# Two transformer-block layers in one kernel: weight roundings moved ahead of a body's second probabilities, and the first two bodies' value products released by their own banks

## The chip, the cores and the metric

The kernel runs on one core of a Trainium2 chip. The metric is the device time of one execution in microseconds, as the median of several executions. The five engines work in parallel, each through its own list of instructions in order, and are held together by semaphores alone: TensorE (PE, matrix products), VectorE (DVE), ScalarE (ACT), GpSimd (POOL) and SyncE (SP, which here only starts transfers). Matrix products write into eight banks of PSUM; only DVE and ACT read these banks.

## The reference, cut to what matters

The input is x of 32 x 64 tokens with 512 channels, and a context of the same shape. Layer one is cross attention with 32 query heads that share 8 key/value heads of 128 channels, layer two a routed feed-forward part:

```python
q = rope(layernorm(x) @ Wq)              # 32 heads of 128
k, v = rope(ctx @ Wk), ctx @ Wv          # 8 heads of 128
logits = 30 * tanh(q k^T * 0.0884 / 30)  # within each batch of 64 tokens
x = x + (softmax(where(mask, logits, -1e30)) @ v) @ Wo
h = layernorm(x)
query = h @ Wq2.T
top8 = top_k(query @ Wr.T @ (aux_keys @ Wr.T).T / sqrt(48) + log_rel)
w = softmax over the top8 slots of query . aux_keys / 8 + log_rel
x = x + h + gate(h) * (w @ aux_values @ Wvd.T @ Wvu.T)
```

All arithmetic is float32 in the reference. The kernel keeps that precision by splitting each operand of a large product into a high and a low float16 part, and adds three products for one: high*high, high*low, low*high. "Rounding" a chunk of weights below means making these two parts: ACT writes the high part, DVE then the low part (raw value minus high part).

## The kernel before, in words

The 2048 tokens form 4 groups of 512. One **body** is the attention of one group for one key/value head with its 4 query heads: 32 bodies, numbered 0 to 31. Up to body 23 all four groups of a head follow one another; from body 24 (`GROUP_MAJOR`) the last two heads alternate, so that a group is finished after every second body and its feed-forward part can be carried by later bodies (27 and on). Body 25 is `FFN_SETUP`. There is no scheduler: the order on each engine is written out by hand in four functions `body`, one per engine, which `walk` calls for bodies 0 to 30.

Bodies overlap by one. While body n computes its scores, probabilities and value products, the same body projects the queries, key and values of body n+1 (m = n+1) and the output of body n-1. On **PE** a body is: `score(n, 0)` and `score(n, 1)`; for h = 0 to 3 a query projection `project_q(m, h)` and an output projection `project_o(n-1, h)`, with `sums(n, 0)`, `sums(n, 1)` (softmax denominators) behind h = 0 and 1 and `project_k(m)` at h = 3; then `values(n, 0)`, `project_v(m)`, `values(n, 1)`. The second index of score, sums and values is the column, one half of the body's 8 batches. Each column goes around the engines: exponentials on ACT (`capped_exponentials`), mask on POOL, sums on PE, reciprocal on DVE (L1323), a trip through DRAM that spreads the reciprocal over the partitions (SP, `spread`), the product on POOL (`probabilities`, L1178), the high part on ACT (`p_high`, L843), the low part on POOL (`p_low`, L1182). Then PE multiplies with the values (L447).

The rotated queries come from DVE (`rotate_q`: L1281, twice L1284, L1289), their high parts from ACT (`q_high`, L827), their low parts from POOL (`q_low`, L1127). The rotated key goes through `rotate_k` (DVE), `k_high` (ACT, L832) and `k_low` (DVE, L1313); the next body's scores wait for `k_low` and the last `q_low`. The results of the value products are rounded by `a_high` (ACT, L849) and `a_low` (DVE, L1250), which frees the two banks `pv_ps`; `values(n, 1)` waits for `a_low(n, 0)`.

Two special stretches matter here.

*Bodies 0 and 1* (in the code `ln` = 2 and 3) also normalise and transpose token groups 2 and 3 of x. PE transposes into four banks for group 2 (`out_ps` for chunks 0 and 1, `pv_ps` for 2 and 3), and into the two banks `pv_ps` twice for group 3, chunks 0 and 1 and then chunks 2 and 3 (L477). ACT and DVE empty the banks (`xt_high`, L811; `xt_low`, L1276, which counts `xt_lo`). `values(n, 0)` writes into `pv_ps` and so waits for `xt_lo` (L721, L722). In body 0 PE runs 28 matmuls (`keep_warm`) ahead of that wait, whose result nobody reads. Body 1 also splits the context of group 3 (`ctx_high`, ACT L804; `ctx_low`, POOL L1122).

*Bodies 24 and 25* round the last two weight chunks, 30 and 31 (a chunk is 128 x 1280), which up to body 23 has its place between `a_high(n, 0)` and `a_high(n, 1)`. Chunk 30 is done in two parts, of 512 columns (`V_PART`) and of 768; the raw chunks share one buffer, so chunk 31 is loaded (SP, L355 and L356) when chunk 30 is done. PE waits for the first part of chunk 30 ahead of `project_v` in body 24 (L725), and for chunk 31 ahead of the first `project_o` in body 26 (L696).

Of the kernel before, what the change touches and what calls it, by code (L numbers as in the profile page):

```python
# [19 lines left out]
NG = TOKENS // GROUP  # L20
# [59 lines left out]
def xattn_ffn_kernel(nc, x, ctx_t, mask_t, weights, consts, ffn_w, out):  # L80
    with ExitStack() as stack:
# [198 lines left out]
        def late_chunk(n):  # L280

            return n + CHUNKS - 1 + len([d for d in TWO_CHUNKS if d <= n])
# [89 lines left out]
        def _(pe):  # L372
# [270 lines left out]
            def body(n, ln=None):  # L643
# [75 lines left out]
                if n == 0:  # L719
                    keep_warm(HOLD_VALUES, score_ps[0], 2 * P)  # L720
                if ln is not None:  # L721
                    pe.wait_ge(xt_lo, KC * (ln + 1))  # L722
                values(n, 0)
                if n == GROUP_MAJOR:
                    pe.wait_ge(w_split, GROUP_MAJOR + 3)  # L725
# [66 lines left out]
        def _(act):  # L792
# [162 lines left out]
            def body(n, ln=None):  # L955
# [22 lines left out]
                if ln != 2:  # L978
                    p_high(n, 0)
                q_high(m, 1)  # L980
                if n == FFN_SETUP:
                    act.wait_ge(ffn_in, 32)
                    nc.scalar.activation(fw16[:, 0, :], fw[:, 0:F_LR], ACT.Copy, scale=FFN_SCALE).then_inc(fw_hi, 1)
                    act.wait_ge(rk_ps, 1)
                    nc.scalar.copy(rkT, pv_ps[0][0:RDIM, 0:SLOTS]).then_inc(rk_ok, 1)
                    act.wait_ge(av_ps, 1)
                    nc.scalar.copy(avT, pv_ps[1][0:VB, 0:SLOTS]).then_inc(av_ok, 1)
                if ln is None:
                    p_high(n, 1)
                q_high(m, 2)  # L990
                if ln == 2:
                    xt_high(ln, (2, 3))
                    p_high(n, 0)
                    xt_high(ln, (0, 1))
                if ln == NG - 1:
                    act.wait_ge(ctx_split, 3)
                    xt_high(ln, (0, 1))
                if n == GROUP_MAJOR:
                    split_chunk_hi(KV_HEADS * CHUNKS - 2, 0, V_PART)
                if n == FFN_SETUP:  # L1000
                    act.wait_ge(av2_ps, 1)
                    nc.scalar.copy(av2, pv_ps[0][:, :]).then_inc(av2_ok, 1)
# [1 line left out]
                    values_copy(second, pv_ps, (0, 1))  # L1004
                if ln == NG - 1:
                    p_high(n, 1)
                q_high(m, 3)
                if first is not None:
                    query_copy(first, pv_ps[0])
                    uncertainty_copy(first, pv_ps[1])  # L1010
                    routed_copy(first, pv_ps)
                    uncertainty_square(first)
                if ln == 2:
                    p_high(n, 1)
                if ln == NG - 1:
                    xt_high(ln, (2, 3))
                if n > 0:
                    k_high(m)
                if ln == NG - 1:
# [2 lines left out]
                    gelu_function(first)  # L1022
                if second is not None:
                    values_copy(second, pv_ps, (2, 3))
                a_high(n, 0)
                if ln == 2:
                    split_first_hi(5)
                    scale_last()
# [7 lines left out]
                if n == GROUP_MAJOR:  # L1036
                    act.wait_ge(o_ps, TPG * n)
                    split_chunk_hi(KV_HEADS * CHUNKS - 2, V_PART, W_CHUNK - V_PART)
                if n == FFN_SETUP:
                    split_chunk_hi(KV_HEADS * CHUNKS - 1)  # L1040

            walk(body)

# [201 lines left out]
        def _(dve):  # L1245
# [248 lines left out]
            def body(n, ln=None):  # L1494
# [10 lines left out]
                for h in range(QPK):  # L1505
                    if h == QPK - 1 and ln == 2:
                        xt_low(ln, (2, 3))
                    rotate_q(m, h)
                    if h == 2 and ln == NG - 1:
                        xt_low(ln, (0, 1))  # L1510
                    if h in (1, 2) and first is not None:
                        hidden_low(first, pv_ps, (0, 1) if h == 1 else (2, 3))
                    if h == QPK - 1:
                        if ln == 2:
                            xt_low(ln, (0, 1))
                        if n > 0:
                            rotate_k(m)
                        if first is not None:
                            logits(first, pv_ps[1])
                            routing_scores(first, pv_ps)  # L1520
                            gelu_argument(first)
                        if ln == NG - 1:
                            xt_low(ln, (2, 3))
                    if adds:
                        add_output(n - 1, h)
                    if h == 0:
                        if first is not None:
                            open_normalise(first)
                        if second is not None:
                            row_sums(second)  # L1530
                            weigh(second)
                    if h < 2:
                        inverse_sum(n, h)
                    if h == 2:
                        if n == GROUP_MAJOR:
                            split_w_lo(KV_HEADS * CHUNKS - 2, w_raw[:, :], 0, V_PART)
                    if h < 2 and n in TWO_CHUNKS:
                        split_w_lo(late_chunk(n) - 1, w_raw[:, :], h * W_CHUNK // 2, W_CHUNK // 2, done=h == 1)
                if n > 0:
                    k_low(m)  # L1540
                a_low(n, 0)
                if ln == 2:
                    split_first_lo(4)
                if first is not None:
# [17 lines left out]
                if n == FFN_SETUP:  # L1562
                    dve.wait_ge(ffn_in, 32)
                    nc.vector.tensor_scalar(half_b2[:, :], fw[:, F_S + 2:F_S + 3], 0.5, None, ALU.mult).then_inc(half_ok, 1)
                    dve.wait_ge(fw_hi, 1)
                    minus(fw16[:, 1, :], fw[:, 0:F_LR], FFN_SCALE, fw16[:, 0, :]).then_inc(fw_lo, 1)
                    split_w_lo(KV_HEADS * CHUNKS - 1, w_raw[:, :], late=1)

            walk(body)

# [156 lines left out]
```

## Time and profile before

| what | value |
|---|---|
| time, median of 3 executions | 1105.41 us (1103.52 to 1111.13) |
| the profiled execution, its own time | 1108.1 us |
| its span | 1106.3 us |
| PE busy | 1063.7 us, 96% of the span |
| DVE, POOL, ACT busy | 879.3, 464.4, 388.4 us |
| granted TensorE clock, mean | 0.987 of full speed |

The trace is of the profiled execution. Its times are microseconds from the first instruction. A row of the timeline merges neighbouring instructions of one kind; a number in square brackets at its end is how long the engine stood idle ahead of it, and what released it. Granted clock 1.00 is 2.4 GHz, 0.50 is 1.2 GHz. Since PE is busy for 96% of the span, the places that count are the few at which PE stands, and those at which its clock is low.

### The profile page before, as it was taken

To read this page: it belongs to the slowest core of one execution; us is meant where nothing else is said; L and a number is where in the kernel's file an instruction comes from. 1 tells how busy PE (TensorE), PEld (TensorE's weight loads), DVE (VectorE), ACT (ScalarE), POOL (GpSimd) and SP (SyncE) were. 2 spreads that over 40 slices of the span, in tenths; PEclk is the share of its full clock that TensorE was granted. 3 is DMA by queue.
4 is the path that set the end of the run, shared out by engine and by line. 5 is a ranking of instruction groups with operands and counts; after the bars stand their busy time and mean duration, and the time that the engine had idled before them with its cause. 6 is when DMAs were issued, how large, how long until landed. Compare 5 with 4: busy or idle time off the path is not lost.

```text
span 1106.3 us, 18696 instructions
## 1 busy us (share of the span) xinstructions
PE 1063.7 (96%) x7544; PEld 563.5 (51%) x7544; DVE 879.3 (79%) x1313; ACT 388.4 (35%) x668; POOL 464.4 (42%) x377
## 2 busy tenths in 40 slices
PE   8988999999999999999999999999999999999876
PEld 6554554455555555554455555555445554554443
DVE  6978877777878887887777877788667968867587
ACT  4555323233333333322233333343223332333324
POOL 4664544434333444344433334444343353343415
PEclk9989999999999999999999999999999999999998
DMA  9101201111111111101111111112110000000004
GB/s 374 48 16 58 58 30 44 44 44 44 42 37 44 58 44 45 43 21 44 44 44 44 44 35 44 37 42 67 62 44 20 11 11 20 20 2 20 20 0 152
DMA packets 45861, 53.14 MB, mean 48 GB/s; under 512 B 3792, under 2 KB 37200, under 8 KB 45136
## 3 DMA queue, kind: packets, MB, share of 16 engines
q1 hardware_dynamic: 44336, 49.65, 13.6%
q10 hardware_dynamic: 1440, 2.30, 0.6%
q8 instruction: 60, 0.98, 0.4%
q14 instruction: 25, 0.20, 0.1%
HBM read 47.48 MB, written 4.46 MB: 47 GB/s over the span
## 4 chain that ended last, share of the span: by engine, by line
PE 77%; DVE 14%; DMA 2%; issue 2%; ACT 2%; POOL 2%; ACTq 0%; SPq 0%; DVEq 0%
PE proj_ps L376 38%; PE out_ps L376 25%; PE pv_ps L447 4%; PE score_ps L425 4%; DVE rot_s L1284 3%; PE score_ps L433 2%; DVE rot_c L1281 1%; DVE rot_c L1289 1%; DMA rden<-rden_d 1%; DVE attn L1250 1%; PE pv_ps L588 1%; DVE rden_c L1323 1%; DMA m_u<-mask_t_dram 1%; DVE xT L1276 1%; DMA rden_d<-rden_c 1%
## 5 line engine op out<-in xcount | busy, mean ns | idle before, releaser
L376 PE MATMUL out_ps<-w,attn 128*128 128x512 f16 x1536 | 353.5, 380 | 0.8 <-DVE w L1250 0.8
L376 PE MATMUL proj_ps<-xT,w 128*128 128x512 f16 x1524 | 350.6, 380 | 2.0 <-DVE rden L1284 1.1
L376 PEld LDWEIGHTS out_ps<-w,attn 128*128 128x128 f16 x1536 | 150.1, 98 | 184.3 <-issue 6.2
L376 PEld LDWEIGHTS proj_ps<-xT,w 128*128 128x128 f16 x1524 | 141.7, 98 | 177.9 <-issue 18.8
L1127 POOL TENSOR_TENSOR qT<-rot_c,qT 128x512 f16<-128x512 f32 x128 | 148.9, 1164 | 149.6 <-ACT qT L827 149.6
L1281 DVE TENSOR_TENSOR rot_c<-proj_ps,cos_q 128x512 f32<-128x512 f32 x128 | 87.7, 685 | 129.7 <-PE proj_ps L376 129.6
L1173 POOL TENSOR_TENSOR e<-e,mask 128x512 f32<-128x512 f32 x64 | 81.3, 1295 | 233.2 <-ACT e L953 233.2
L1284 DVE TENSOR_TENSOR rot_s<-proj_ps,sin_q 64x512 f32<-64x512 f32 x256 | 176.2, 688 | 3.4
L843 ACT CAST prob<-e 128x512 f16<-128x512 f32 x64 | 39.5, 618 | 346.9 <-POOL e L1178 346.9
L1178 POOL TENSOR_TENSOR e<-e,rden 128x512 f32<-128x512 f32 x64 | 81.7, 1276 | 186.5 <-DMA rden<-rden_d 186.5
L1289 DVE TENSOR_TENSOR rot_c<-rot_c,rot_s 128x512 f32<-128x512 f32 x155 | 134.5, 867 | 5.4
L827 ACT CAST qT<-rot_c 128x512 f16<-128x512 f32 x128 | 78.6, 616 | 163.8 <-DVE rot_c L1289 161.3
L1250 DVE SCALAR_TENSOR_TENSOR attn<-pv_ps,attn 128x512 f16<-128x512 f32 x128 | 82.2, 684 | 25.8 <-ACT attn L849 24.3
L1343 DVE SCALAR_TENSOR_TENSOR x_res<-out_ps,x_res 128x512 f32<-128x512 f32 x128 | 87.5, 683 | 9.9 <-PE out_ps L376 9.3
L376 PE MATMUL proj_ps<-w,cT 128*128 128x128 f16 x1536 | 93.3, 222 | 0.0
L376 PEld LDWEIGHTS proj_ps<-w,cT 128*128 128x128 f16 x1536 | 87.9, 99 | 6.8 <-issue 6.7
L1182 POOL TENSOR_TENSOR prob<-e,prob 128x512 f16<-128x512 f32 x64 | 86.8, 1356 | 3.3 <-ACT prob L843 3.3
L849 ACT ACTIVATE attn<-pv_ps 128x512 f16<-128x512 f32 x128 | 69.2, 592 | 47.4 <-PE pv_ps L447 47.4
L376 PE MATMUL proj_ps<-cT,w 128*128 128x512 f16 x372 | 85.4, 379 | 0.0
L447 PE MATMUL pv_ps<-prob,v 64*128 64x256 f16 x768 | 54.3, 275 | 12.1 <-DVE xT L1276 5.9
L1323 DVE RECIPROCAL rden_c<-score_ps 128x128 f32<-128x128 f32 x64 | 60.7, 948 | 0.0
L376 PEld LDWEIGHTS proj_ps<-cT,w 128*128 128x128 f16 x372 | 36.2, 98 | 44.8 <-issue 1.6
(214 smaller groups left out, 917.1 us busy)
## 6 DMA issues: line engine op xcount, KB each, us to landing
w_raw<-weights_dram SPq DMA_DIRECT2D x28, 640.0 KB, 3.9
rden<-rden_d SPq DMA_DIRECT2D x128, 128.0 KB, 2.9
x_res<-x_dram SPq DMA_DIRECT2D x3, 1024.0 KB, 17.4
out_dram<-x_res SPq DMA_DIRECT2D x12, 256.0 KB, 2.0
w<-weights_dram SPq DMA_DIRECT2D x2, 640.0 KB, 11.9
cT<-ctx_t_dram SPq DMA_DIRECT2D x4, 256.0 KB, 4.8
x_res<-x_dram ACTq DMA_DIRECT2D x4, 256.0 KB, 5.2
cT<-ctx_t_dram SPq DMA_DIRECT2D x1, 1024.0 KB, 12.7
```

The costliest lines, as they stand in the source:

```text
L376: last = nc.tensor.matmul(out_ap, a, b, start=i == 0, stop=i == len(terms) - 1)
L447: last = nc.tensor.matmul(pv_ps[j][:, cols], v[rows, a, 2 * f + pp, :], prob[rows, b, f, cols], start=i == 0, stop=i == 2)
L827: nc.scalar.copy(qT[:, 0, h, :], rot_c[:, h % 2, :]).then_inc(q_hi, 1)
L1127: nc.gpsimd.tensor_tensor(qT[:, 1, h, :], rot_c[:, h % 2, :], qT[:, 0, h, :], ALU.subtract).then_inc(q_lo, 1)
L1173: nc.gpsimd.tensor_tensor(by_batch(e[:, f, :]), by_batch(e[:, f, :]), over_batches(mask01[:, :]), ALU.mult).then_inc(masked, 1)
L1178: nc.gpsimd.tensor_tensor(e[:, f, :], e[:, f, :], rden[:, f, :], ALU.mult).then_inc(probs, 1)
L1182: nc.gpsimd.tensor_tensor(prob[:, 1, f, :], e[:, f, :], prob[:, 0, f, :], ALU.subtract).then_inc(p_lo, 1)
L1250: return nc.vector.scalar_tensor_tensor(out=dst, in0=src, scalar=scale, in1=hi, op0=ALU.mult, op1=ALU.subtract)
L1281: nc.vector.tensor_tensor(by_batch(pair[0]), by_batch(bank[:, :]), over_batches(cos), ALU.mult)
L1284: last = nc.vector.tensor_tensor(by_batch(pair[1][to, :]), by_batch(bank[of, :]), over_batches(sin[of, :]), ALU.mult)
L1289: return nc.vector.tensor_tensor(pair[0], pair[0], pair[1], ALU.add)
L1343: nc.vector.scalar_tensor_tensor(out=tile, in0=out_ps[p % 2][:, :], scalar=1.0 / (A_SCALE * W_SCALE), in1=tile, op0=ALU.mult, op1=ALU.add) ...
```

## The change

The change moves instructions on ACT and DVE and loosens one count on PE; no instruction is added or taken away.

- PE: in body 0 `values(0, 0)` waits for 10 instead of 12 counts of `xt_lo`. The order of the copies in body 0 is chunks 2, 3, 0, 1, so that the tenth count is the copy out of the second `pv_ps` bank. In body 1 the count stays at 16, all copies.
- ACT, body 0: `p_high(0, 1)` ahead of the last `q_high`.
- ACT, body 1: `xt_high` of chunks 2 and 3 ahead of the last `q_high`; `a_high(1, 0)` ahead of `k_high` and of the context's high part.
- DVE, body 1: `xt_low` of chunks 2 and 3 ahead of `rotate_k`; `a_low(1, 0)` ahead of `k_low`.
- ACT, body 24: the first part of chunk 30 ahead of `p_high(24, 1)` and `q_high(25, 2)`.
- ACT and DVE, body 25: chunk 31 from the end of the body to a place ahead of `p_high(25, 1)` (ACT) and behind the third output addition (DVE).

```diff
@@ PE, body @@
                 if ln is not None:
-                    pe.wait_ge(xt_lo, KC * (ln + 1))
+
+                    pe.wait_ge(xt_lo, KC * ln + 2 if ln == 2 else KC * (ln + 1))
                 values(n, 0)
@@ ACT, body @@
                 q_high(m, 1)
+                if n == GROUP_MAJOR:
+                    split_chunk_hi(KV_HEADS * CHUNKS - 2, 0, V_PART)
                 if n == FFN_SETUP:
...
                     nc.scalar.copy(avT, pv_ps[1][0:VB, 0:SLOTS]).then_inc(av_ok, 1)
+                    split_chunk_hi(KV_HEADS * CHUNKS - 1)
                 if ln is None:
                     p_high(n, 1)
                 q_high(m, 2)
...
                     p_high(n, 0)
                     xt_high(ln, (0, 1))
+                    p_high(n, 1)
                 if ln == NG - 1:
                     act.wait_ge(ctx_split, 3)
                     xt_high(ln, (0, 1))
-                if n == GROUP_MAJOR:
-                    split_chunk_hi(KV_HEADS * CHUNKS - 2, 0, V_PART)
...
                 if ln == NG - 1:
                     p_high(n, 1)
+                    xt_high(ln, (2, 3))
                 q_high(m, 3)
...
-                if ln == 2:
-                    p_high(n, 1)
                 if ln == NG - 1:
-                    xt_high(ln, (2, 3))
+                    a_high(n, 0)
                 if n > 0:
                     k_high(m)
...
-                a_high(n, 0)
+                if ln != NG - 1:
+                    a_high(n, 0)
...
-                if n == FFN_SETUP:
-                    split_chunk_hi(KV_HEADS * CHUNKS - 1)
@@ DVE, body @@
                         if ln == 2:
                             xt_low(ln, (0, 1))
+                        if ln == NG - 1:
+                            xt_low(ln, (2, 3))
                         if n > 0:
                             rotate_k(m)
...
-                        if ln == NG - 1:
-                            xt_low(ln, (2, 3))
...
                         if n == GROUP_MAJOR:
                             split_w_lo(KV_HEADS * CHUNKS - 2, w_raw[:, :], 0, V_PART)
+                        if n == FFN_SETUP:
+                            split_w_lo(KV_HEADS * CHUNKS - 1, w_raw[:, :], late=1)
...
+                if ln == NG - 1:
+                    a_low(n, 0)
                 if n > 0:
                     k_low(m)
-                a_low(n, 0)
+                if ln != NG - 1:
+                    a_low(n, 0)
...
-                    split_w_lo(KV_HEADS * CHUNKS - 1, w_raw[:, :], late=1)
```

On DVE, at the end of body 1 (line numbers of the changed kernel are one higher: L1276 becomes L1277 and so on), the order before is: the rotation of the last query, the rotation of the key, the two copies `xT<-pv_ps` (`xt_low`), an output addition, `k_low` (`kT`), the two `attn` (`a_low(1, 0)`).

```order
L1281 TENSOR_TENSOR rot_c<-proj_ps1,cos_q 128x512
L1284 TENSOR_TENSOR rot_s<-proj_ps1,sin_q 64x512 x2
L1289 TENSOR_TENSOR rot_c<-rot_c,rot_s 128x512
L1281 TENSOR_TENSOR rot_c<-proj_ps0,consts_sb 128x512
L1284 TENSOR_TENSOR rot_s<-proj_ps0,consts_sb 64x512 x2
L1289 TENSOR_TENSOR rot_c<-rot_c,rot_s 128x512
L1276 TENSOR_TENSOR xT<-pv_ps0,xT 128x512
L1276 TENSOR_TENSOR xT<-pv_ps1,xT 128x512
L1343 SCALAR_TENSOR_TENSOR x_res<-out_ps1,x_res 128x512
L1313 TENSOR_TENSOR kT<-rot_c,kT 128x512
L1250 SCALAR_TENSOR_TENSOR attn<-pv_ps0,attn 128x8x64
L1250 SCALAR_TENSOR_TENSOR attn<-pv_ps1,attn 128x8x64
```

The two copies now stand ahead of the key's rotation, and the two `attn` ahead of `kT`; the piece from the copies on reads in the changed kernel:

```order
L1277 TENSOR_TENSOR xT<-pv_ps0,xT 128x512
L1277 TENSOR_TENSOR xT<-pv_ps1,xT 128x512
L1282 TENSOR_TENSOR rot_c<-proj_ps0,consts_sb 128x512
L1285 TENSOR_TENSOR rot_s<-proj_ps0,consts_sb 64x512 x2
L1290 TENSOR_TENSOR rot_c<-rot_c,rot_s 128x512
L1344 SCALAR_TENSOR_TENSOR x_res<-out_ps1,x_res 128x512
L1251 SCALAR_TENSOR_TENSOR attn<-pv_ps0,attn 128x8x64
L1251 SCALAR_TENSOR_TENSOR attn<-pv_ps1,attn 128x8x64
L1314 TENSOR_TENSOR kT<-rot_c,kT 128x512
```

So `k_low`, for which the scores of body 2 wait, is now the last of these.

On ACT, in the second half of body 24, the order before has the rounding of 512 columns (`w<-w_raw`) behind `p_high(24, 1)` (`prob`) and `q_high(25, 2)` (the `qT` behind it):

```order
L827 CAST qT<-rot_c 128x512
L843 CAST prob<-e 128x512
L827 CAST qT<-rot_c 128x512
L794 ACTIVATE w<-w_raw 128x512
L827 CAST qT<-rot_c 128x512
L832 CAST kT<-rot_c 128x512
```

And in the changed kernel, from the same `q_high(25, 1)` on:

```order
L828 CAST qT<-rot_c 128x512
L795 ACTIVATE w<-w_raw 128x512
L844 CAST prob<-e 128x512
L828 CAST qT<-rot_c 128x512 x2
L833 CAST kT<-rot_c 128x512
```

The rounding now stands directly behind `q_high(25, 1)`, ahead of the instruction that waits for POOL's probabilities.

## Rows read from the trace of the kernel before

**Rows 1.** Timeline of PE, bodies 0 to 2: start us, us, engine, line, what [idle before].

```profile
62.61 1.46 PE L447 MATMUL pv_ps<-prob,v 64*128 64x256 f16 x12 [3.66 <-DVE xT L1276]
64.01 4.86 PE L376 MATMUL proj_ps<-w,cT 128*128 128x128 f16 x48
...
69.56 1.50 PE L425 MATMUL score_ps<-qT,kT 128*64 128x256 f16 x24
...
73.59 2.75 PE L376 MATMUL out_ps<-w,attn 128*128 128x512 f16 x12
...
99.39 0.83 PE L447 MATMUL pv_ps<-prob,v 64*128 64x256 f16 x12 [2.24 <-DVE xT L1276]
100.15 2.85 PE L376 MATMUL proj_ps<-w,cT 128*128 128x128 f16 x48
103.83 0.83 PE L447 MATMUL pv_ps<-prob,v 64*128 64x256 f16 x12 [0.83 <-DVE attn L1250]
104.59 1.50 PE L425 MATMUL score_ps<-qT,kT 128*64 128x256 f16 x24
```

**Rows 2.** Busy time by stretch, us, each engine's busy us, PEclk near the end.

```profile
61.50:62.00 0.50, 0.00 (x0) 0.00 (x0) 0.50 (x2) 0.50 (x2) 0.00 (x0) 0.50 0.00 0
```

**Rows 3.** Timeline of POOL, ACT and DVE, end of body 0.

```profile
58.43 1.16 POOL L1182 TENSOR_TENSOR prob<-e,prob 128x512 f16<-128x512 f32 x1
59.55 1.26 POOL L1178 TENSOR_TENSOR e<-e,rden 128x512 f32<-128x512 f32 x1
...
67.59 2.61 POOL L1140 TENSOR_TENSOR w<-w 128x1280 f16<-128x1280 f32 x1 [2.72 <-ACT w L794]
...
61.39 0.62 ACT L827 CAST qT<-rot_c 128x512 f16<-128x512 f32 x1 [2.41 <-DVE rot_c L1289]
...
64.12 1.08 ACT L849 ACTIVATE attn<-pv_ps 128x512 f16<-128x512 f32 x2 [1.59 <-PE pv_ps L447]
65.09 2.43 ACT L794 ACTIVATE w<-w 128x1280 f16<-128x1280 f32 x2
...
61.28 1.28 DVE L1276 TENSOR_TENSOR xT<-out_ps,xT 128x512 f16<-128x512 f32 x2
```

**Rows 4.** Timeline of DVE and POOL, end of body 1.

```profile
95.32 0.68 DVE L1281 TENSOR_TENSOR rot_c<-proj_ps,consts_sb 128x512 f32<-128x512 f32 x1
...
98.05 1.28 DVE L1276 TENSOR_TENSOR xT<-pv_ps,xT 128x512 f16<-128x512 f32 x2
...
99.84 2.65 DVE L1313 TENSOR_TENSOR kT<-rot_c,kT 128x512 f16<-128x512 f32 x1
102.41 1.27 DVE L1250 SCALAR_TENSOR_TENSOR attn<-pv_ps,attn 128x512 f16<-128x512 f32 x2
...
99.80 2.13 POOL L1122 TENSOR_TENSOR cT<-c_raw,cT 128x1024 f16<-128x1024 f32 x1 [2.52 <-ACT cT L804]
```

**Rows 5.** All of line 1313: count, ns min/median/max, first and last start us.

```profile
L1313 DVE TENSOR_TENSOR kT<-rot_c,kT x30: 681/692/2645, 99.8 to 1018.1; 128x512 f16<-128x512 f32 x30
```

**Rows 6.** Timeline of PE, from the end of body 24 to body 26.

```profile
799.12 1.46 PE L447 MATMUL pv_ps<-prob,v 64*128 64x256 f16 x12 [2.60 <-DVE attn L1250]
800.51 2.27 PE L425 MATMUL score_ps<-qT,kT 128*64 128x256 f16 x24
...
839.72 2.76 PE L376 MATMUL out_ps<-w,attn 128*128 128x512 f16 x12 [0.81 <-DVE w L1250]
```

**Rows 7.** Timeline of ACT and DVE, bodies 24 to 26.

```profile
783.01 0.61 ACT L827 CAST qT<-rot_c 128x512 f16<-128x512 f32 x1
...
789.72 1.21 DVE L1250 SCALAR_TENSOR_TENSOR w<-w_raw,w 128x512 f16<-128x512 f32 x1 [3.65 <-ACT w L794]
...
825.33 0.69 DVE L1281 TENSOR_TENSOR rot_c<-proj_ps,cos_q 128x512 f32<-128x512 f32 x1 [1.90 <-PE proj_ps L376]
...
838.18 1.48 DVE L1250 SCALAR_TENSOR_TENSOR w<-w_raw,w 128x1280 f16<-128x1280 f32 x1
```

**Rows 8.** The page, DMA issues: what, queue, xcount, KB each, us to landing.

```profile
w_raw<-weights_dram SPq DMA_DIRECT2D x28, 640.0 KB, 3.9
```

## The prediction, made before the changed kernel ran

> **What bounds the kernel now.** I read the page first: PE is busy for 96% of the span, so a change pays only where PE stands or runs at the low clock. Next the waits of PE, and then its timeline around the few long ones. Three places are in reach of this change. At the end of body 0 PE stands 3.66 us ahead of the first value products, until DVE has copied x out of the banks; at the end of body 1 it stands 2.24 us for the same reason and then 0.83 us for the rounding of the first column's result [rows 1]. At the end of body 24 it stands 2.60 us, and in body 26 0.81 us for the low part of a weight chunk [rows 6]. Then I read the granted clock by half microseconds: in the first gap it has fallen to 0.50 before PE restarts [rows 2], which is 1.2 GHz instead of 2.4. There the value products take 1.46 us and the value projection 4.86 us, against 0.83 and 2.85 us at the end of body 1 [rows 1], where the clock did not fall. The gap of body 24 costs clock too: its value products take 1.46 us and the scores behind them 2.27 us [rows 6], against 0.83 and 1.50 us [rows 1]. Last I read the other engines in these places, for what is late next.
>
> **Body 0.** PE is free at 62.61 - 3.66 = 58.95. With the count lowered, the first value products need the low part of the probabilities, done at 58.43 + 1.16 = 59.59 [rows 3], so they start at about 59.65 and the gap shrinks to 0.7 us. I take it that the clock stays up, since it stayed up through 2.24 us in body 1. Then value products (0.76 us from start to start) and projection (2.8 us) end at about 63.2. The second value products wait for three things. Their probabilities: POOL's product ends at 59.55 + 1.26 = 60.81; ACT's high part, now ahead of the last query, takes 0.6 us, which just fits before 61.39, where the query's high part was bound by DVE anyway; POOL's low part adds 1.16: 62.6. The first column's result: ACT starts it behind the query, at 62.0, DVE has finished its copies at 61.28 + 1.28 = 62.56 and takes it up there [rows 3]; from DVE's start to the value products it was 103.83 - 102.41 = 1.42 us in body 1 [rows 1, 4], so they start at 63.98. This is what decides, and PE stands 0.8 us for it. The scores of body 1 follow 0.76 us later, at 64.74 instead of 69.56: **4.8 us gained**, 2.6 of them clock. If the clock fell all the same, 2.2 would be left.
>
> What is late next: the first output projection waits for a weight part that POOL makes after ACT has scaled it. ACT goes from 62.0 on through the results (0.97 us) and the weights (2.43 us) to 65.4, and POOL's 2.61 us end at 68.0 [rows 3]; PE wants them at 73.59 - 4.82 = 68.77 [rows 1]. That is 0.7 us to spare, and so costs nothing. The rest of body 1 hangs on the scores and on PE's own products; I let it follow by the whole 4.8 us.
>
> **Body 1**, in the times of the kernel before. The last two copies of x now start where the key's rotation started, at 95.32, and end at 96.6 [rows 4]; PE is free at 99.39 - 2.24 = 97.15 [rows 1]. The 2.24 us vanish, with 0.5 us to spare. The key's rotation (98.05 - 95.32 = 2.73 us) ends 1.2 us later than before; after an output addition (0.6 us) DVE rounds the first column's result at 99.85, and the second value products start 1.42 us on, at 101.27, instead of 103.83. But the key's low part now stands behind this, at 101.05, and the scores of body 2 wait for it. In the kernel before, this instruction took 2.65 us [rows 4], where the median of its line is 0.69 and no other of the 30 is long [rows 5]: it started at 99.84, POOL's split of the context had started at 99.80, and it ended 0.56 us after POOL's end. The change leaves this pair as it was. POOL's split hangs on the end of the key's rotation through two ACT instructions, DVE's key part through the addition and the two roundings in place of the two copies, which take 1.27 and 1.28 us. Both move by 1.2 us, and POOL still starts 0.04 us ahead, at 101.0. So I take the long case: 101.0 + 2.13 + 0.56 = 103.7, scores at 103.75 instead of 104.59, **0.8 us gained**. In the short case the key part ends before the value products do, the scores start at 101.27 + 0.76 = 102.03, and the gain is 2.6 us. These are the two ends. I take the lower because the one row with this pair is of that kind.
>
> The Trainium skill, page "SBUF — State Buffer", section "Who interferes with whom", gives the mechanism: a DVE instruction with two inputs in SBUF and a GpSimd instruction that reads SBUF exclude each other for a whole instruction, and the one that starts first wins. The 2.65 us agree. By that rule the reordering cannot win the full 2.6 us unless it also turns around who starts first, which is the first rival below.
>
> **Body 24.** DVE stood 3.65 us, until 789.72, for ACT's rounding of 512 columns [rows 7]. That now follows `q_high(25, 1)`, which ends at 783.6, so DVE finds it ready at 786.1, and does it in time that was idle. PE's 2.60 us go, and with them the low clock: 1.46 - 0.83 + 2.27 - 1.50 = 1.40 us [rows 1, 6]. That makes 4.0. DVE's part can hold up POOL and by it a later rotation; I take off 0.2: **3.8 us gained**. The lower end is 2.6, without the clock.
>
> **Body 25.** Chunk 31's low part (1.48 us) moves into an idle time of 1.90 us on DVE; so it is hidden, and its cover is PE's own query projection. ACT's high part moves to a place ahead of the second probabilities, where ACT waits for POOL. If either cover were gone, its 1.3 to 1.5 us would reach the last query rotation. What it removes is the wait in body 26 [rows 6, 7]: **0.8 us gained**. The transfer of the chunk moves too: SP issues it when chunk 30 is done, a few us into body 25, and so some 4 us earlier now; it lands 3.9 us after its issue in the median [rows 8].
>
> **The sum** is 4.8 + 0.8 + 3.8 + 0.8 = 10.2 us. The profiled execution took 1108.1 us, 2.7 more than the median of 1105.41; I take the sum off the median: **1095.2 us**.
>
> **The rivals.**
> *The key part starts first.* A difference of 0.04 us can turn over, then POOL waits instead. For it: any delay of ACT at the end of body 1 above 0.05 us does it. Against it: both hang on the same event, and POOL won in the one trace. It gives 1.8 us more: 1093.4.
>
> *A gap remains or costs clock.* Either the copies of body 1 are not done in time (0.5 us to spare; they hang on ACT, which hangs on PE's transposes) and up to 2.2 us are lost, or the clock falls in one of the new gaps (0.8 us; 0.6 and 1.7 us in body 1), which cost 1.4 us after body 24 and 2.6 us after body 0. Against it: 2.24 us passed without a fall. It gives 1096.6 to 1097.8.
>
> *Less clock to win back.* A gap of 2.24 us kept the clock and one of 2.60 us lost it, so the timed executions may not all have lost it in body 24. Then the gain there is 2.6 instead of 3.8: 1096.4. The Trainium skill, page "TensorE: Matmul & The Clock Gate", section "What's actually happening", says that the activity monitor runs freely and is not started by the kernel, so the same gap may fall differently from one execution to the next. One trace can't show that.
>
> *The moved chunk stalls ACT.* Place: body 25, `split_chunk_hi` of chunk 31, now ahead of the second probabilities and of two query roundings in ACT's list. It decides if the chunk lands later than ACT arrives. ACT was at the same place of body 24 at 783.0 [rows 7]; a body later, 34 us by the scores and the first output projections [rows 1, 6], and 4 us earlier, that is 813. The chunk is issued at about 800, so it would have to be under way for 13 us before it cost anything, and for 23 us before the kernel became slower than before, against a median of 3.9 us [rows 8]. At 35 us it would give 1095 + 22 = 1117. This is the case on the slower side.
>
> *The loosened count does nothing*, because something else holds body 0's value products until 62.6. Their other two waits were met by 59.6, so I give it hardly anything; the time would be 1100.
>
> **Chances.** Forecast 0.52, key part first 0.20, a remaining gap or clock 0.13, less clock 0.10, no effect in body 0 0.02, a stall of ACT and other losses 0.03. About 1% is what a measurement can tell from no change, and the three executions shown lie within -0.2 and +0.5% of their median. 1% is 1094.4: the forecast lies 0.8 us short of it, so some 4 in 10 of its chance go below, most of the first rival's, and little of the others'. Faster by over 1%: 0.38; within 1%: 0.59; slower: 0.03. The range goes from the first rival less the scatter of 1.9 us to the dearest remaining gap with as much on top: 1091 to 1100.
>
> **What would show it.** In the changed trace, the stretch from the scores of body 1 to the same point before: 4.8 us earlier. The first value products with at most 0.8 us idle ahead of them and 0.83 us long. In body 1 no idle time ahead of the first value products, and some 1.7 us ahead of the scores of body 2 with a long `kT`; no such idle time if the rival holds. At the end of body 24 no wait and clock 1.00, and none in body 26. The prediction is wrong if the clock falls near 60 or 800 us, if new idle time appears ahead of the first output projection of body 1, or if the four gains are there and the tail gives them back.

## The result and the profile after

The changed kernel takes 1100.51 us (median of 7 executions, 1099.79 to 1101.81); the kernel before, timed beside it on the same chip, 1107.19 us (median of 7, 1103.52 to 1111.13). The ratio is 0.9938 with an interval of 0.9917 to 0.9958: 6.7 us less where 10.2 were forecast, and 0.5 us above the range. The gain is clear of zero, and smaller than 1%.

First the head of the page of the changed kernel; the last line is the granted clock in 40 equal slices.

```profile
span 1099.6 us, 18696 instructions
PE 1061.0 (96%) x7544; PEld 561.3 (51%) x7544; DVE 882.7 (80%) x1313; ACT 388.6 (35%) x668; POOL 462.0 (42%) x377
PEclk9999999999999999999999999999999999999987
```

Of 6.7 us of span, PE's busy time gave 2.7 (1063.7 before) and idle time the other 4.0. Next the timeline of PE at the ends of bodies 0 and 1, which answers to [rows 1].

```profile
60.11 0.83 PE L447 MATMUL pv_ps<-prob,v 64*128 64x256 f16 x12 [0.84 <-issue]
60.88 2.85 PE L376 MATMUL proj_ps<-w,cT 128*128 128x128 f16 x48
64.41 0.83 PE L447 MATMUL pv_ps<-prob,v 64*128 64x256 f16 x12 [0.68 <-DVE attn L1251]
65.17 1.50 PE L425 MATMUL score_ps<-qT,kT 128*64 128x256 f16 x24
...
92.69 0.83 PE L447 MATMUL pv_ps<-prob,v 64*128 64x256 f16 x12
93.45 2.85 PE L376 MATMUL proj_ps<-w,cT 128*128 128x128 f16 x48
96.74 0.83 PE L447 MATMUL pv_ps<-prob,v 64*128 64x256 f16 x12 [0.43 <-DVE attn L1251]
99.24 1.50 PE L425 MATMUL score_ps<-qT,kT 128*64 128x256 f16 x24 [1.67 <-issue]
```

The wait of 3.66 us is 0.84 now, the value products take 0.83 instead of 1.46 us and the projection 2.85 instead of 4.86. In body 1 the 2.24 us are gone, and 1.67 us of idle time stand ahead of the scores of body 2. The two rows behind that gap, DVE and POOL of the same kernel, answer to [rows 4]:

```profile
96.51 2.63 DVE L1314 TENSOR_TENSOR kT<-rot_c,kT 128x512 f16<-128x512 f32 x1
...
96.47 2.12 POOL L1123 TENSOR_TENSOR cT<-c_raw,cT 128x1024 f16<-128x1024 f32 x1 [3.72 <-ACT cT L805]
```

POOL is again 0.04 us ahead, and the key part again takes 2.63 us. At the end of body 24 [rows 6] the timeline of PE now reads:

```profile
793.73 0.83 PE L447 MATMUL pv_ps<-prob,v 64*128 64x256 f16 x12 [0.52 <-DVE attn L1251]
794.49 1.50 PE L425 MATMUL score_ps<-qT,kT 128*64 128x256 f16 x24
...
834.84 2.76 PE L376 MATMUL proj_ps<-xT,w 128*128 128x512 f16 x12
837.44 2.75 PE L376 MATMUL out_ps<-w,attn 128*128 128x512 f16 x12
```

2.60 us became 0.52, not nothing, and the output projections of body 26 have no wait. Where the time went is best read by bodies: the time from the start of one body's scores (L425) to the next one's, from the timeline of PE. The columns with means are over three traced executions of each kernel: the first, and the two that the first experiment adds for each.

| stretch | before, first trace | after, first trace | gain | mean of 3 before | mean of 3 after | gain | forecast |
|---|---|---|---|---|---|---|---|
| up to body 0 | 39.48 | 39.81 | -0.33 | 39.50 | 39.61 | -0.11 | 0 |
| body 0 | 30.08 | 25.36 | 4.72 | 29.36 | 25.36 | 4.00 | 4.8 |
| body 1 | 35.03 | 34.07 | 0.96 | 35.02 | 34.04 | 0.98 | 0.8 |
| bodies 2 to 23 | 662.54 | 664.58 | -2.04 | 662.85 | 663.29 | -0.44 | 0 |
| bodies 24 and 25 | 67.58 | 63.94 | 3.64 | 67.04 | 64.19 | 2.85 | 3.8 |
| body 26 | 31.06 | 30.08 | 0.98 | 31.07 | 30.08 | 0.99 | 0.8 |
| bodies 27 to 30 | 156.75 | 156.99 | -0.24 | 156.79 | 156.74 | 0.05 | 0 |
| behind | 83.78 | 84.77 | -0.99 | 83.58 | 84.44 | -0.86 | 0 |
| span | 1106.3 | 1099.6 | 6.7 | 1105.2 | 1097.7 | 7.5 | 10.2 |

In the first pair of traces the four gains are there, 10.3 us where 10.2 were forecast, and 3.6 are lost at places that the change doesn't touch: 0.86 in body 10, 0.86 in body 23, 0.99 behind body 30, the rest in small pieces. So the question was whether the change causes these losses, or whether they come and go.

### The profile page after: what moved, and what is told of

The parts are those of the page before. It is cut to its first block, busy times and chain, and to the rows that moved or that the text cites. A ratio compares the mean times of both kernels' runs of the same rounds, so it can differ in the third digit from the quotient of the medians.

```text
span 1099.6 us, 18696 instructions
## 1 busy us (share of the span) xinstructions
PE 1061.0 (96%) x7544; PEld 561.3 (51%) x7544; DVE 882.7 (80%) x1313; ACT 388.6 (35%) x668; POOL 462.0 (42%) x377
## 4 chain that ended last, share of the span: by engine, by line
PE 75%; DVE 14%; DMA 3%; POOL 2%; issue 2%; ACT 2%; SPq 0%; ACTq 0%; DVEq 0%
PE proj_ps L376 37%; PE out_ps L376 25%; PE pv_ps L447 4%; PE score_ps L425 4%; DVE rot_s L1285 3%; PE score_ps L433 2%; DVE rot_c L1290 2%; DMA rden<-rden_d 2%; DVE rot_c L1282 2%; DVE attn L1251 1%; PE pv_ps L588 1%; DVE rden_c L1324 1%; DMA m_u<-mask_t_dram 1%; DMA rden_d<-rden_c 1%; POOL e L1179 1%
## 5 line engine op out<-in xcount | busy, mean ns | idle before, releaser
L1290 DVE TENSOR_TENSOR rot_c<-rot_c,rot_s 128x512 f32<-128x512 f32 x155 | 138.7, 895 | 5.4
```

Of the source, the lines that this page charges most:

```text
L1290: return nc.vector.tensor_tensor(pair[0], pair[0], pair[1], ALU.add)
```

## The experiments

**Both kernels again.** `before_2`, `before_3`, `after_2` and `after_3` are the two kernels without any edit, one traced execution each.

> The kernel before, unchanged, for a second trace. Both theories: body 0, from scores to scores, 30.1 us, body 1 35.0, bodies 24 and 25 together 67.6, body 26 31.1. Theory 1 (what the change gave back is chance of an execution): bodies 2, 10, 15 and 23 are sometimes longer than 30.1 us here too, by up to 0.9 us each, and the tail behind the last scores lies between 81 and 85 us. Theory 2 (the change causes it): bodies 10 and 23 are 30.1 us again, and the tail is 83.8 us as in the first trace.

> The changed kernel, unchanged, for a second trace. Both theories: body 0 25.4 us, body 1 34.1, bodies 24 and 25 together 63.9, body 26 30.1. Theory 1: the 0.86 us of body 10 and of body 23 come and go, and the tail differs from 84.8 us by 1 us or more. Theory 2: bodies 10 and 23 are 30.9 us again and the tail 84.8.

> The kernel before once more, third trace. As the second: theory 1, a longer body 2, 10 or 23 in at least one of the three traces of this kernel; theory 2, none beyond body 2's 0.2 us.

> The changed kernel once more, third trace. Theory 1: not the same sum of the extra time in bodies 2, 10, 15 and 23 (2.0 us in the first trace) in all three; theory 2: the same within 0.3 us.

Measured: 1105.23 and 1107.71 us before, 1097.72 and 1099.54 after. Bodies 10 and 23 took 30.25 and 30.08, 30.32 and 30.07 in the kernel before, 30.09 and 30.46, 30.32 and 30.08 in the changed one; the 30.9 did not come back in these. (Later it did, in body 10 of `only_first`, body 23 of `only_late`, body 20 of `all_three` and body 21 of `before_warm`: 30.95, 30.95, 30.94 and 30.97 us.) Behind body 30 it was 83.98 and 82.97 before, 83.28 and 85.26 after. Most of the loss is a matter of the single execution, as theory 1 has it. But so is a part of the gain: both theories had body 0 of the kernel before at 30.1 us and its bodies 24 and 25 at 67.6, and it took 28.94 and 29.07, 65.98 and 67.57. The value products and the projection of body 0 in `before_2`, then the value products and scores at the end of its body 24, on PE:

```profile
62.53 1.46 PE L447 MATMUL pv_ps<-prob,v 64*128 64x256 f16 x12 [3.73 <-DVE xT L1276]
63.93 3.65 PE L376 MATMUL proj_ps<-w,cT 128*128 128x128 f16 x48
...
797.60 0.83 PE L447 MATMUL pv_ps<-prob,v 64*128 64x256 f16 x12 [2.59 <-DVE attn L1250]
798.36 1.50 PE L425 MATMUL score_ps<-qT,kT 128*64 128x256 f16 x24
```

The same in `before_3`:

```profile
62.86 1.42 PE L447 MATMUL pv_ps<-prob,v 64*128 64x256 f16 x12 [3.69 <-DVE xT L1276]
64.21 3.86 PE L376 MATMUL proj_ps<-w,cT 128*128 128x128 f16 x48
...
799.34 0.83 PE L447 MATMUL pv_ps<-prob,v 64*128 64x256 f16 x12 [2.52 <-DVE attn L1250]
800.11 2.70 PE L425 MATMUL score_ps<-qT,kT 128*64 128x256 f16 x24
802.74 3.19 PE L376 MATMUL proj_ps<-xT,w 128*128 128x512 f16 x12
```

The waits are the same as in [rows 1, 6], to 0.1 us. What the low clock costs behind them is not: against 0.83 and 2.85 us at the upper level, body 0 lost 2.64 us in the first trace (0.63 + 2.01), 1.43 and 1.60 in these; against 0.83 and 1.50 us, body 24 lost 1.40, nothing, and 1.63 (1.20 in the scores, and 0.43 in the projection behind them, which takes 2.76 us at the upper level). For body 0 the prediction had taken its price from the dearest of three executions, for body 24 from the middle one.

**Each part alone.** `only_first` is the changed kernel with chunks 30 and 31 rounded at their old places:

```
 q_high(m, 1)
-if n == GROUP_MAJOR: split_chunk_hi(KV_HEADS * CHUNKS - 2, 0, V_PART)
 ...
 xt_high(ln, (0, 1))
+if n == GROUP_MAJOR: split_chunk_hi(KV_HEADS * CHUNKS - 2, 0, V_PART)
 (chunk 31 likewise, on ACT and on DVE)
```

`only_late` is the kernel before with these lines moved the other way, bodies 0 and 1 untouched.

> Only the part of bodies 0 and 1; bodies 24 and 25 as before. If the gains add and are what three traces of either kernel show: body 0 25.4 us from scores to scores, body 1 34.0, bodies 24 to 26 together 97 to 98.6; against the kernel before 4.0 us (body 0: 29.4 less 25.4, the mean of three) + 1.0 = 5.0 us faster, ratio 0.9955. If body 0 always gave the 4.8 us of the prediction: 5.6 us, 0.9949. If the tail takes back what comes early (the rival that the shift in time costs clock there): 3.5 to 4, 0.9965, and a tail above 84 us.

> Only the part of bodies 24 and 25; bodies 0 and 1 as before. Bodies 24 to 26 together 94.0 to 94.5 us, body 0 between 28.9 and 30.1, body 1 35.0. Against the kernel before 3.8 us faster (98.1 less 94.3, means of three traces), ratio 0.9966; by the first trace alone 4.6 us, 0.9958; if the tail takes it back, 2.5 to 3 us, 0.9975, and a tail above 84 us.

Measured: `only_first` 1103.17 us, ratio 0.9971 (0.9956 to 0.9985), `only_late` 1103.37, ratio 0.9972 (0.9957 to 0.9986), beside 1106.51 for the kernel before (median of 21, 1103.39 to 1110.14). That is 3.3 and 3.1 us, together 6.5, near the changed kernel's 6.7. `only_first` has bodies 0 and 1 at 25.31 and 34.32 and leaves bodies 24 to 26 at 98.47; `only_late` has 94.28 there. Each part acts in its own place. The times spoke rather for the rival, that the stretch behind body 30 gives some of it back: 0.9955 lies just outside the interval of `only_first`, and for `only_late` both 0.9966 and 0.9975 lie inside. Behind body 30 they took 84.00 and 84.59 us, against 83.0 to 84.0 before; all the traces together, in the next section, speak against it.

One expected figure was missed: body 0 of `only_late`, which has the order of the kernel before, took 28.13 us and not 28.9 to 30.1. Its rows of DVE, POOL and PE show why; the first is DVE's row in the first trace of the kernel before, where POOL had started 0.18 us ahead, at 59.55 [rows 3]:

```profile
59.73 1.62 DVE L1289 TENSOR_TENSOR rot_c<-rot_c,rot_s 128x512 f32<-128x512 f32 x1
...
59.70 0.69 DVE L1288 TENSOR_TENSOR rot_c<-rot_c,rot_s 128x512 f32<-128x512 f32 x1
...
60.04 1.49 POOL L1177 TENSOR_TENSOR e<-e,rden 128x512 f32<-128x512 f32 x1 [0.33 <-DMA rden<-rden_d]
...
61.65 0.83 PE L447 MATMUL pv_ps<-prob,v 64*128 64x256 f16 x12 [2.73 <-DVE xT L1275]
```

In this execution the reciprocals came later, POOL started behind DVE, and the addition that ends a query's rotation took 0.69 us, not 1.62 to 1.70 as in the three traces of the kernel before. So about 0.9 us of the 3.66 us wait came from the two engines' order, which the prediction had looked for in body 1 alone. In the changed kernel it works the other way: in `tail_warm` and `key_late`, where DVE was first here, POOL's product took 1.73 and 1.56 us instead of 1.26, the second value products waited 1.12 and 1.26 us, and body 0 took 25.96 and 25.95 us instead of 25.3 to 25.5.

**Holding a transfer.** In the changed kernel's body 10 the reciprocals of the second column landed late. SP's queue, POOL and PE of the changed kernel there (for SP the duration is that of the issue):

```profile
356.66 1.25 SPq L338 DMA_DIRECT2D rden<-rden_d  x2
357.95 0.60 SPq L305 DMA_DIRECT2D w_raw<-weights_dram  x1
...
361.32 1.27 POOL L1179 TENSOR_TENSOR e<-e,rden 128x512 f32<-128x512 f32 x1 [1.94 <-DMA rden<-rden_d]
...
370.98 0.83 PE L447 MATMUL pv_ps<-prob,v 64*128 64x256 f16 x12 [0.79 <-DVE attn L1251]
```

POOL starts 4.66 us behind the issue, with a weight load issued 1.29 us behind it on the same queue. `late_load` is the changed kernel with one wait more on SP:

```
 if n in TWO_CHUNKS:
+    sp.wait_ge(rden_in[1], 32 * (n + 1))
     load_next_w(late_chunk(n))
```

> The changed kernel, but in bodies 2, 10 and 23 the second weight load waits on SP until the second column's reciprocals have landed. Theory: that load, issued 1.3 us behind the reciprocals' transfer, makes them late in some executions, ACT then stands ahead of the second probabilities with a query behind them, and PE stands 0.4 to 0.9 us at the body's end. Then bodies 2, 10 and 23 are 30.1 us each in the trace (30.1 to 30.9 in the traces of the changed kernel), and the time is 1 us below the changed kernel's, ratio 0.993. Rival: the lateness is the transfer's own scatter, and the three bodies are as long as before now and then, no gain. Against it could work that the load, 2 to 3 us later, holds up ACT in the next body.

Measured: 1099.62 us (median of 6, 1098.80 to 1101.77), ratio 0.9941 (0.9927 to 0.9956). SP's queue and POOL of this kernel in body 10:

```profile
355.44 1.25 SPq L338 DMA_DIRECT2D rden<-rden_d  x2
359.08 0.33 SPq L305 DMA_DIRECT2D w_raw<-weights_dram  x1
...
359.13 1.27 POOL L1180 TENSOR_TENSOR e<-e,rden 128x512 f32<-128x512 f32 x1 [0.95 <-DMA rden<-rden_d]
```

The same way now takes 3.69 us, and bodies 2, 10 and 23 take 30.12, 30.08 and 30.08. But `after_2` has 30.09 in body 10 with the load where it was, body 20 took 30.59 here, and the interval holds the changed kernel's 0.9938: the time does not tell the two apart. A count over all the traces does better. From the issue of the second column's reciprocals to POOL's product it took over 3.9 us in 18 of the 33 bodies 2, 10 and 23 that have the load 1.3 us behind (at most 4.77), in 16 of the 266 other bodies from 2 to 23, which have no such load, and in 1 of the 9 in which it was held (body 23 of `key_late`, 4.34). So with the load behind them the reciprocals are late far more often, in about half of the cases, and in the kernel before too; held back, it makes them late hardly ever. PE loses little by it: up to 0.9 us in body 10.

**Matmuls in the tail.** `tail_warm` is the changed kernel with 9, 20 and 14 matmuls, whose results nobody reads, in three waits behind body 30. (In float32 each of them is two in the rows: 20 are x40.)

> The changed kernel with matmuls whose result nobody reads in three waits of PE behind the last scores: 9 ahead of the first transposes of the third group, 20 ahead of the last query product, 14 between the two pairs of slot values. Theory: what the trace of the changed kernel lost at the end is clock, since PE comes out of these waits at 0.50. Then the clock stays at 1.00 there, the tail behind the last scores is 78 to 80 us instead of 83.3 to 85.3, its scatter shrinks, and the time is 5 us below the changed kernel's, ratio 0.989. Rival: the tail is bound by DVE and ACT, PE's clock is hidden, and the tail shrinks by 1 us or less.

Measured: 1098.62 us (1097.17 to 1102.00), ratio 0.9934 (0.9917 to 0.9951); behind body 30 it took 81.31 us. The expected 0.989 was missed, and the rival's 1 us too: in the trace some 3 us are won behind body 30. The interval is nearly the changed kernel's, so the time alone shows no gain. PE of `tail_warm`: fillers, then the products behind them, and the start of body 2:

```profile
99.19 2.27 PE L425 MATMUL score_ps<-qT,kT 128*64 128x256 f16 x24 [1.68 <-issue]
101.39 3.62 PE L376 MATMUL proj_ps<-xT,w 128*128 128x512 f16 x12
...
1058.82 4.63 PE L528 MATMUL score_ps<-ones_m 128*128 128x128 f32 x40
1064.43 2.82 PE L588 MATMUL pv_ps<-cT,fw 128*64 128x512 f16 x12 [0.98 <-DVE cT L1432]
```

Behind the same wait of 5.4 us, not filled, the products of L588 took 4.32, 4.57 and 5.30 us in the three traces of the kernel before, and 5.30, 5.30 and 4.62 in those of the changed one; here they take 2.82. So the clock behind body 30 falls in both kernels, for a longer or shorter stretch. The other two rows show what the prediction had thought unlikely: in the 1.68 us gap ahead of body 2, as long as in the changed kernel, the clock fell in this execution, and the scores and the projection lost 1.63 us against the 1.50 and 2.76 that they take at the upper level.

**The key part first.** `key_first` is the changed kernel with one ACT instruction of body 1 moved, so that POOL's split starts later:

```
-if ln == NG - 1: ctx_high(NG - 1, 0, PART // 2)
 ...
 split_chunk_hi(late_chunk(n))
+if ln == NG - 1: ctx_high(NG - 1, 0, PART // 2)
```

> The changed kernel with one move more: in body 1 ScalarE rounds the first half of the last context piece behind the weight chunk instead of ahead of it, so that GpSimd's subtraction of that piece starts over 1 us after VectorE's low key part. Theory (the 2.63 us of the key part and the 1.67 us gap that PE has ahead of the scores of body 2 come from the order in which the two engines start, 0.04 us apart): the key part takes about 0.69 us, the gap is gone, body 1 goes from 34.07 to about 32.4 us, 1.6 to 1.7 us are gained beside the changed kernel (about 1098.8 beside 1100.5), and body 2 is never at a lower clock at its start. Rival (the key part is long whenever GpSimd works anywhere near it, or GpSimd's later subtraction is held up and PE then waits for the context part): the key part stays at 2 us or more, or a gap of the same size stands at another place of bodies 1 and 2; the time stays at 1100 to 1101.

Measured: 1098.67 us (1095.72 to 1100.29), ratio 0.9921 (0.9905 to 0.9936), beside 1108.48 for the kernel before (median of 15, 1102.63 to 1112.21). PE, DVE and POOL of `key_first` at the end of body 1, with PE's value products at the end of body 2:

```profile
97.06 1.50 PE L425 MATMUL score_ps<-qT,kT 128*64 128x256 f16 x24
...
127.52 0.83 PE L447 MATMUL pv_ps<-prob,v 64*128 64x256 f16 x12 [1.07 <-DVE attn L1251]
...
96.06 0.68 DVE L1314 TENSOR_TENSOR kT<-rot_c,kT 128x512 f16<-128x512 f32 x1
...
97.19 2.95 POOL L1123 TENSOR_TENSOR cT<-c_raw,cT 128x1024 f16<-128x1024 f32 x1 [4.87 <-ACT cT L805]
```

The key part takes 0.68 us, the idle time is gone, and body 1 takes 32.47 instead of 34.07 us. So what the prediction took for the cause of the 2.65 us is shown: who starts first decides. The prediction had added the Trainium skill, page "SBUF — State Buffer", section "Who interferes with whom": such a pair excludes each other for a whole instruction. The trace agrees, with 0.68 us for the same instruction once it starts first. Of the 1.60 us, body 2 gives 0.65 back: it takes 31.22 us, with 1.07 us ahead of its second value products, against 30.57 and 0.42 in the first trace of the changed kernel (30.14 and 30.48 us in the other two). The time was near the expected 1098.8, but its interval overlaps the changed kernel's; the cause is shown by the rows, not by the time.

**Two and three moves together.** `key_late` is `key_first` with SP's wait of `late_load`, `all_three` has the matmuls of `tail_warm` too.

> The changed kernel with two moves more: that of the last context piece behind the weight chunk on ScalarE in body 1, and the second weight load of bodies 2, 10 and 23 held on SP until the reciprocals of its second column have landed. Theory (both take away an idle time of PE of their own): body 1 about 32.4, bodies 10 and 23 at 30.1 to 30.3 each, about 1098.0, that is 1.6 us under the changed kernel with the held load alone (1099.6). Rival (what is gained there is given back by the clock in the tail, whose stretch at half clock is longer or shorter from execution to execution): tail over 85 us in the profile and the time at 1099 to 1100.

> The changed kernel with the context piece behind the weight chunk in body 1, the held second weight load in bodies 2, 10 and 23, and 43 matmuls whose results nobody reads in three waits of the tail. Theory (the gains add): body 1 about 32.4, bodies 10 and 23 at 30.1 to 30.3, tail about 81.3 where the kernels without the fillers have 83.3 to 85.3; 1.7 + 0.5 + 1.9 under the changed kernel, about 1096.4, ratio to the kernel before about 0.991. Rival (the fillers of the tail stand in front of work whose wait they outlast, as the waits of 0.8 to 1.0 us behind them may say, and save clock only where the clock had fallen): no lower than the same kernel without the fillers, about 1098.

Measured: `key_late` 1097.75 us (1096.62 to 1098.85), ratio 0.9906 (0.9890 to 0.9922); `all_three` 1097.27 us (1095.46 to 1098.03), ratio 0.9899 (0.9884 to 0.9915). Body 1 takes 32.23 and 32.33, body 2 31.24 and 31.16 in spite of the held load, body 10 30.08 in both, body 23 30.65 and 30.07: in `key_late` it missed the expected 30.1 to 30.3. Behind body 30 they took 83.61 and 82.53, so neither the rival's 85 nor the 81.3 of `tail_warm`. `all_three` has the lowest median of this case, and its interval just parts from the changed kernel's, but not from those of `key_late` and `key_first`. What holds body 2 at 31.2 no run tested. The traces point at SP: in the three kernels with the moved context piece it issues the next context load only when POOL's split has ended (100.17 us behind 100.14 in `key_first`), the weight load stands behind that, at 100.55, and ACT gets that chunk 8.9 to 9.2 us into body 2, against 6.2 to 7.9 in the three traces of the changed kernel.

**Filling the wait of body 0.** `before_warm` is the kernel before with more fillers. (The wait that they fill is for the low parts of x, not of the context as the expectation has it.)

```
-WARM_UP, HOLD_SCORE, HOLD_VALUES = 30, 12, 14
+WARM_UP, HOLD_SCORE, HOLD_VALUES = 30, 12, 29
```

> The kernel before with 29 instead of 14 matmuls on ones in body 0, so that they reach almost to the end of the 3.66 us wait for the low parts of the context [rows 1]; the wait itself stays. It parts the clock's share of body 0 from the wait's. Theory (the idle time lets the clock fall, and how much that costs differs by execution): the clock stays at its upper level, body 0 is 27.3 to 27.7 us instead of 28.9 to 30.1, and the kernel gains 1.3 to 2.6, ratio about 0.9985; the wait's own share, up to the 25.4 us of the changed kernel, is then 2.1 us. Rival (the clock falls here whether PE is idle or not): value products and projections stay at half speed behind the fillers, body 0 at 29 to 30, ratio 1.000.

Measured: 1107.28 us (median of 11), ratio 0.9990 (0.9975 to 1.0005). PE of `before_warm` at the ends of bodies 0 and 1:

```profile
55.60 6.64 PE L528 MATMUL score_ps<-ones_m 128*128 128x128 f32 x58
62.62 0.83 PE L447 MATMUL pv_ps<-prob,v 64*128 64x256 f16 x12 [0.37 <-DVE xT L1276]
63.38 2.85 PE L376 MATMUL proj_ps<-w,cT 128*128 128x128 f16 x48
...
96.80 1.25 PE L447 MATMUL pv_ps<-prob,v 64*128 64x256 f16 x12 [2.29 <-DVE xT L1276]
97.98 4.02 PE L376 MATMUL proj_ps<-w,cT 128*128 128x128 f16 x48
```

Body 0 takes 27.50 us as expected: the clock falls because PE stands. The wait's own share is 27.50 - 25.36 = 2.14 us; the clock's is what 28.94, 29.07 and 30.08 are above 27.50, so 1.4 to 2.6. In the trace the rival is out; the time cannot tell, since 0.9985 and 1.000 both lie in its interval. The profile also shows what took some of the gain back: the gap of body 1, which in the kernel before kept the clock at 2.24 us [rows 1], lost it here at 2.29, and body 1 took 35.77 instead of 35.0.

## Why the prediction missed

**Right.** Body 0's new order: value products at 60.11 behind 0.84 us of idle time (0.7 forecast), second ones behind 0.68 (0.8), clock up, no wait ahead of the first output projection. Body 1: no wait ahead of the first value products; POOL 0.04 us ahead again, key part of 2.63 us, 1.67 us of idle time ahead of the scores of body 2 (1.7); 0.96 us gained for 0.8. This held in all the traces with this order of bodies 0 and 1 (34.0 to 34.3 us for body 1), so the first rival, that the key part starts first, did not come true by itself. Chunk 31's moved parts are hidden, and body 26 gains 0.98 for 0.8. The loosened count works, ACT does not stall.

**Wrong, first: the base.** The sum came from an execution of 1108.1 us and was taken off the median of three, 1105.41. With more runs that median is 1107.19, 1106.51 and 1108.48, so it was 1.1 to 3.1 us too low. And the profiled execution's 2.7 us above it were in part the dear clock, whose price the sum then took off the median once more. 10.2 off 1107.19 would be 1097.0, inside the range but still 3.5 us too low, so the base is 1.8 of the 5.3 us by which 1095.2 missed.

**Wrong, second: body 0's clock term.** 2.6 us were written down as its price; over three executions it was 2.64, 1.43 and 1.60, mean 1.9. That is 0.7 of the 4.8. The rival "less clock to win back" was stated for body 24 alone, where the gap was near one that had kept the clock; in body 0 the clock did fall each time, but for how long differed just as much. In `only_late`, with a wait of 2.73 us, it cost 1.62.

**Wrong, third: bodies 24 and 25.** "PE's 2.60 us go" missed what is late next: the second value products still wait for the rounding of the first column's result, 0.52, 0.81 and 0.86 us in the three traces. The 0.2 us taken off for POOL were too few. DVE's weight part, which was to fall into idle time, met POOL's product of the second column: DVE took 0.68, 1.60 and 1.51 us for it, POOL 1.80, 1.26 and 1.26 for its own. That isn't all of it, as in `late_load` neither was long and the wait was 0.80. The clock's 1.40 us, taken whole, were 1.40, 0 and 1.63, mean 1.0. Together 2.85 us for 3.8: the rival that there is less clock to win back held, in one execution of three. The sentence that the Trainium skill was cited for there (page "TensorE: Matmul & The Clock Gate", section "What's actually happening": the monitor runs freely) agrees with the rows: a gap of 2.59 us kept the clock in one execution, and one of 2.52 us lost it in another.

**Wrong, fourth: nothing was set aside for the rest.** The four places give 8.8 us by the means, not 10.2; the span gives 7.5, as 1.3 are lost elsewhere, most of it behind body 30. That one was listed as what would prove the prediction wrong ("the tail gives them back"). With all the traces it looks like chance: behind body 30 the five with the old order of chunks 30 and 31 took 83.78, 83.98, 82.97, 84.00 and 85.10 (mean 84.0), the seven with the new order and no fillers 84.77, 83.28, 85.26, 84.59, 84.65, 82.05 and 83.61 (mean 84.0). Likewise the stalls of bodies 10 and 23, which come and go in kernels of either order. So the change takes some 8.8 us from its places (8.5 with the bodies of all the traces that have the same order there), and the measured 4.6 to 9.2 us (the interval of the ratio, of 1107.19) is in keeping with it. That the median moved by 6.7 and not by 8.8 is not explained further than by that scatter. The 3.5 us of gain that the forecast had too much are then 0.8 in body 0 and 1.0 in bodies 24 and 25, less 0.4 that bodies 1 and 26 won above their forecast, 1.3 lost elsewhere, and 0.8 between the spans of three traces and the medians of seven.

## What to carry to other kernels

A price that depends on the clock is no number but a range: take it from several executions, or bound it by a full price and by none, and don't take terms of one slow trace off a median that does not contain them. When a long wait is taken away, find the next one at the same place by its own chain, since it is seldom zero. Two instructions of DVE and POOL that start within a few tenths of a microsecond, on a chain that PE waits for, make it worth reading which is first: here moving one ACT instruction shortened one of them from 2.63 to 0.68 us.

## What the runs showed of the hardware

The length of PE's idle time alone does not tell whether the granted clock falls: at the same places 2.59 us kept it (`before_2`) and 2.52 us lost it (`before_3`), 2.32 kept it (`only_late`) and 2.29 lost it (`before_warm`), and 1.68 kept it in `after_2`, `after_3`, `late_load` and `only_first` and lost it in `tail_warm`. Where it fell behind equal waits of 3.66 to 3.73 us, the loss was 1.43 to 2.64 us. Filling the wait with matmuls kept the clock up in body 0 (value products 0.83 instead of 1.46 us).

The reciprocals of a column, two transfers of 128 KB, were used 4.66 us behind their issue with a weight load of 640 KB issued 1.29 us behind them on the same queue, and 3.69 us with that load held back. With the load behind them it was over 3.9 us in 18 of 33 bodies, with the load held in 1 of 9.

Where an instruction of DVE and one of POOL, each with two inputs in SBUF, met in bodies 0 and 1, the one that started later was the long one. DVE's key part took 2.63 to 2.65 us when POOL's split of the context had started 0.04 us ahead, and 0.68 us when it started 1.1 us ahead of POOL's. DVE's addition in body 0 took 1.62 to 1.81 us where POOL's product had started up to 0.18 us ahead of it; where it was first itself it took 0.69 us, and POOL's product 1.49 to 1.73 instead of 1.26.
